# Token lists and gathered tiles in place of sorted rows, in a two-layer attention and expert kernel

## The edit

Each token's expert is now chosen in the first layer's turns, batch by batch: twelve small operations of VectorE (`choose`), one exponential of ScalarE, a running count on GpSimd (`add_up`) and two small products (`rank_tokens`). GpSimd writes only the token's number, into a list per expert in DRAM (`place`). The normalised rows are written unsorted, once per batch (`write_rows`). After the first layer a table of tiles is made, the lists are gathered and turned, and each tile's rows are gathered by an indirect transfer twelve steps ahead of the tile (`gather_tile`).

The transfers of a stack are split in two (twelve become twenty-four). The second layer's projections of batches 2 to 7 come half a turn earlier. A tile's chain takes 14 steps, not 6, and the first tile comes 24 steps earlier. The expert rows are read back, and seven batches are gated and written, during the last attention turn; the last batch's gate is prepared ahead of its attention rows and written in two halves.

```diff
-STACK_IN = 2 * PARTS * 16
+STACK_IN = 4 * PARTS * 16
...
+EARLY = 2
 Q_AT, V_AT = (5, 7, 9), 13
...
+LATE_Q_AT, LATE_SUM_AT, LATE_STACK_AT = (16, 18, 21), (24, 25), 3
...
-FIRST_TILE, LAST_TILE = STEPS + 26, STEPS * B - 10
-FETCH_FROM = 21
-TX, TH, TM, TY = 0, 2, 4, 6
+FIRST_TILE, LAST_TILE = STEPS + 2, STEPS * (B - 1) - 4
+TABLE_AT, LISTS_AT, FLOAT_AT, TURN_LISTS_AT, FETCH_FROM = 14, 20, 23, 25, 30
+GATHER, TX, TH, PRE, TANH, TM, TY, TADD, SEND, WEIGHTS = -12, 0, 3, 4, 5, 7, 9, 10, 14, 12
+Y_AT, Y_TANH_AT = 8, 10
...
-                    for r, part in enumerate(order):
-                        sp.dma_start(dst[FD * r:FD * r + FD, GH * g:GH * g + GH, :], parts[:, i, part, g, :])\
-                            .then_inc(stack1_in[g].sem, 16)
+                    for half in range(2):
+                        for r, part in enumerate(order):
+                            sp.dma_start(dst[FD * r:FD * r + FD, GH * g + 4 * half:GH * g + 4 * half + 4, :],
+                                         parts[64 * half:64 * half + 64, i, part, g, :]).then_inc(stack1_in[g].sem, 16)
...
+            def write_rows(b):
+                wait_for(sp, rows_done, b, NB - 1)
+                sp.dma_start(rows.rearrange("(b n p) d -> b p n d", n=NB, p=P)[b], row_out).then_inc(rows_written, 16)
...
+            def load_y(b):
+
+                if b == 0:
+                    for i in range(IN_RING):
+                        sp.wait_ge(tile_out_done[i], 16 * len(range(i, TILES, IN_RING)))
+                    wait_for(sp, scores_done, B - 2, STEPS - 1)
+                sp.dma_start(y[b], expert_out.rearrange("(b n p) d -> b p n d", n=NB, p=P)[b]).then_inc(batch_in[b], 16)
...
+            def rank_tokens(b):
+
+                bank = take("rk", b, 0)
+                wait_for(pe, cum_step, b, NB - 1)
+                pe.wait_ge(before_done, 3)
+                pe.matmul(bank[:, 0:NB * E], before[:], onehot[:, NB * b:NB * b + NB].rearrange("p n e -> p (n e)"),
+                          start=True, stop=False, skip_group_check=True)
+                last = pe.matmul(bank[:, 0:NB * E], ones[:], cum[:, b % 2].rearrange("p n e -> p (n e)"), start=False,
+                                 stop=True, skip_group_check=True)
...
-            def route_choice():
...
-            def route_scan(n):
...
-            def row_to_sort(n):
...
+            def finish_last():
+
+                b, half = B - 1, NB // 2
+                bank = misc_wait(dve, "s", b, 0).rearrange("p (n d) -> p n d", n=NB)
+                dve.wait_ge(last_ready, 3)
+                for part in range(2):
+                    rows_now = slice(half * part, half * (part + 1))
+                    nc.vector.tensor_tensor(y_tanh[:, b, rows_now], bank[:, rows_now], y_tanh[:, b, rows_now], ALU.mult)\
+                        .then_inc(last_ready, 1)
+                    dve.wait_ge(last_ready, 4 + part)
+                    nc.vector.tensor_tensor(x_all[:, b, rows_now], x_all[:, b, rows_now], y_tanh[:, b, rows_now], ALU.add)\
+                        .then_inc(last_done, 1)
...
-            for b in range(B):
-                combine(b)
...
+            def place(n):
+
+                wait_for(pool, choice, n // NB, PLACED_OP)
+                if n == 0:
+                    pool.wait_ge(filled, 16)
+                g.indirect_dma_start(token_list, bass.IndirectOffsetOnAxis(ap=pos[:, n:n + 1], axis=0),
+                                     token[:, n:n + 1], None).then_inc(listed, 16)
...
-                g.indirect_dma_start(sorted_rows, bass.IndirectOffsetOnAxis(ap=pos[:, n:n + 1], axis=0),
-                                     to_sort[:, n % SRING], None).then_inc(sorted_in[n % SRING], 16)
...
+                g.indirect_dma_start(tile_in[:, k % IN_RING], None, rows,
+                                     bass.IndirectOffsetOnAxis(ap=tile_tok[:, k:k + 1], axis=0),
+                                     bounds_check=B * T - 1, oob_is_err=False).then_inc(tile_in_done[k % IN_RING], 16)
```

## The computation

```python
# layer 0, xn = layernorm(x)
A = (q @ k.T)**2 * causal                  # 16 heads of 16 features, values of 8
s = (A @ v) / (A.sum(-1) + 1e-5) @ Wo      # the chunked recurrence sums to this
g = (silu(xn @ Wg.T) * (xn @ Wu.T)) @ Wd.T # hidden width 384

# layer 1, xn = layernorm(x)
q, k = rope(xn @ Wqa @ Wqb), rope(...)     # 16 heads of 8, 4 key heads
s = softmax(causal(q @ k.T / sqrt(8))) @ v @ Wout + bout
xr = xn * rsqrt(mean(xn**2) + 1e-6) * rms_w
scores = softmax(xr @ gate_w.T); e = argmax(scores)   # 8 experts
g = max(scores) * (silu(xr @ W1[e] + b1[e]) @ W2[e] + b2[e])
```

## Baseline

| | before |
|---|---|
| median of 3 runs | 931.74 us (931.08 to 933.99) |
| profiled execution, its own time | 933.6 us |
| span of its profile | 931.8 us |
| PE busy | 762.5 us (82%) |
| DVE, ACT, POOL busy | 556.9, 467.5, 426.9 us |
| mean granted TensorE clock | 0.914 |

### Profiler output for the unedited kernel

One profiled execution on the slowest core, in us unless ns is written; L12 is line 12 of the kernel. 1 busy time (PEld: TensorE's weight loads), 2 busy tenths in 40 slices (PEclk: granted clock), 3 DMA queues, 4 the chain that ended last, 5 costly groups with the idle time before them and its releaser, 6 DMA issues.

```text
span 931.8 us, 15977 instructions
## 1 busy us (share of the span) xinstructions
PE 762.5 (82%) x5531; PEld 385.9 (41%) x5531; DVE 556.9 (60%) x1335; ACT 467.5 (50%) x912; POOL 426.9 (46%) x601
## 2 busy tenths in 40 slices
PE   3488898999999998788768858989898989888860
PEld 1224343434343443344333425555555555454430
DVE  4234636353535343367879847778887876775326
ACT  1366666666666655511344434555545544554651
POOL 4454444444444344435456843544545353423325
PEclk9689999999999999895778879999999988999975
DMA  3996955555555555326022153252534324222133
GB/s 80 123 156 74 183 69 69 69 69 69 69 68 68 68 70 68 43 99 152 4 40 51 36 131 103 66 119 75 106 124 96 104 69 100 93 96 93 65 91 90
DMA packets 78256, 79.69 MB, mean 86 GB/s; under 512 B 9511, under 2 KB 70929, under 8 KB 78176
## 3 DMA queue, kind: packets, MB, share of 16 engines
q1 hardware_dynamic: 75040, 73.66, 42.2%
q0 software_dynamic: 2272, 4.22, 1.6%
q10 hardware_dynamic: 864, 0.79, 0.8%
HBM read 13.37 MB, written 9.34 MB: 24 GB/s over the span
## 4 chain that ended last, share of the span: by engine, by line
PE 52%; DVE 15%; issue 11%; POOL 9%; ACT 8%; SPq 3%; DMA 1%; ACTq 0%; POOLq 0%; DVEq 0%
PE av_er L771 8%; PE ring_mr_pv L990 6%; PE ring_mr_pv L755 6%; DVE ffn_stack L1573 4%; PE misc L1044 4%; PE misc L1036 4%; PE av_er L971 3%; PE misc L809 3%; PE misc L796 3%; PE ring_mr_pv L949 3%; PE misc L817 2%; PE ring_mr_pv L945 2%; ACT squares_experts L1093 2%; DVE parts_rows L1612 2%; SPq L676 2%
## 5 line engine op out<-in xcount | busy, mean ns | idle before, releaser
L1093 ACT ACTIVATE squares_experts<-ring_mr_pv 128x512 f32<-128x512 f32 x320 | 186.4, 602 | 150.3 <-PE ring_mr_pv L755 147.2
L1197 ACT ACTIVATE q_stack_probs<-av_er 128x512 f32<-128x512 f32 x320 | 174.7, 592 | 90.1 <-PE av_er L971 88.9
L1573 DVE TENSOR_REDUCE ffn_stack<-ring_mr_pv 128x1 f32<-128x512 f32 (+3 forms) x352 | 206.7, 633 | 18.8 <-PE ring_mr_pv L949 16.7
L1748 POOL TENSOR_SCALAR_AFFINE_SELECT squares_experts<-squares_experts 128x640 f32<-128x640 f32 (+2 forms) x192 | 86.6, 483 | 194.0 <-ACT squares_experts L1093 194.0
L755 PE MATMUL ring_mr_pv<-q_stack_probs,k_stack_tiles 96*128 96x512 bf16 (+3 forms) x512 | 118.7, 308 | 11.6 <-DMA q_stack_probs<-parts_rows 11.6
L945 PE MATMUL ring_mr_pv<-mask,ident_b 64*128 64x128 bf16 (+2 forms) x704 | 111.2, 259 | 9.6 <-DVE ffn_stack L1573 8.1
L1845 POOL TENSOR_SCALAR_AFFINE_SELECT q_stack_probs<-q_stack_probs 128x512 f32<-128x512 f32 x128 | 82.7, 672 | 66.2 <-ACT q_stack_probs L1197 65.7
L771 PE MATMUL av_er<-squares_experts,v_ones_stack 128*32 128x512 f32 (+3 forms) x1024 | 98.8, 459 | 6.1 <-POOL squares_experts L1748 6.1
L1870 POOL DMA_INDIRECT expert_out<-sg_tile_out,squares_experts x39 | 39.4, 1011 | 134.4 <-DVE sg_tile_out L1628 132.7
L755 PEld LDWEIGHTS ring_mr_pv<-q_stack_probs,k_stack_tiles 96*128 96x128 bf16 x512 | 42.1, 100 | 118.0 <-ACT squares_experts L1093 52.8
L809 PE MATMUL misc<-xnT_tanh,ffn_stack 128*128 128x512 f32 x96 | 52.3, 626 | 15.7 <-DVE ffn_stack L1298 13.8
(11 more groups left out here) (209 smaller groups left out, 1389.4 us busy)
## 6 DMA issues: line engine op xcount, KB each, us to landing
k_stack_tiles<-squares_experts SPq DMA_DIRECT2D x39, 578.0 KB, 3.3
q_stack_probs<-parts_rows SPq DMA_DIRECT2D x96, 128.0 KB, 4.6
k_stack_tiles<-parts_rows SPq DMA_DIRECT2D x90, 128.0 KB, 6.8
sorted_rows<-nobody SPq DMA_DIRECT2D x1, 2515.5 KB, 21.2
squares_experts<-sorted_rows SPq DMA_DIRECT2D x39, 64.5 KB, 3.1
prep_project<-prep_project SPq DMA_DIRECT2D x36, 64.0 KB
ffn_stack<-prep_project SPq DMA_DIRECT2D x36, 64.0 KB
x_all<-L_attn_hidden_states SPq DMA_DIRECT2D x8, 256.0 KB, 9.4
```

Of the source, the lines that this page charges most:

```text
L1093: nc.scalar.activation(squares[:, c % 2, slot], ring[:, n % RING], ACT.Square)\
L1197: nc.scalar.activation(probs[:, u % 2, group_at(n)].rearrange("p h q -> p (h q)"), er[:, n % ER], ACT.Exp, scale=EXP_SCALE).then_inc(exp_d ...
L1573: nc.vector.tensor_reduce(maxima[:, i, h0:h0 + heads], mr[:, (MB * b + n) % MR, 0:heads * keys].rearrange("p (h k) -> p h k", h=heads), AX ...
L1748: g.affine_select(out=view, in_=view, compare_op=ALU.is_ge, fill=0.0, base=0, pattern=pattern, channel_multiplier=-1).then_inc(masked1.sem, 1)
```

## A guess before measuring

The prediction took two stretches, routing with sorting and the end after the last product, as not bound by TensorE. It summed 931.7 - 28 (routing) - 21 (end) - 5 (chain) + 13 (costs) = 891 us, range 858 to 913.

## Measured

Run time went down by 5.1%.

| | before | after |
|---|---|---|
| median of 4 runs | 931.89 us (931.08 to 933.99) | 884.95 us (882.59 to 886.16) |
| span of the profiled execution | 931.8 us | 884.4 us |

The ratio is 0.949 (95% interval 0.9465 to 0.9515), 47 us less. The head of the page after the change: TensorE does the same work in a shorter span, and GpSimd has 54 us more to do.

A forecast was written before the change was run, and what follows sets the result against it.

The forecast's parts named there:

- the end: Behind TensorE's last product: gating of seven batches moves into the last attention turn, so about 21 of 27 us go.
- the chain's spacing: In the tile chain of the attention turns: closer spacing was to save 5 us.
- Routing out of the attention turns: Routing and sorting, 442.7 to 559.2 us, move into the first layer's turns: 28 us saved, an estimate.
- the tiles' earlier start: Tiles start 24 steps earlier in the attention turns; named with the routing move, without a size of its own.
- ScalarE's wait and the gathers: ScalarE's wait on the first gated batch and 39 gathers on GpSimd: 5 us added together.
- Twice as many stack transfers: First-layer stacks: twelve transfers become twenty-four; 8 us added for this and routing's small operations together.
- routing's small operations: Small operations of the routing moved into the first layer's turns; cost within the 8 us shared with the stack transfers.
- Barely fits: Issuing a stack's twenty-four transfers takes some 15.3 of the 20.7 us between two stacks; with landing this barely fits.
- The rival: Stack transfers land 3.5 us late in each of sixteen half turns, 56 us, ending at about 934 us; slower: chance 0.05.

## Looking back

### Why the prediction was right in the sum and wrong in its terms

The sum, 891 us in a range of 858 to 913, held the 884.95 us, but its terms erred in both directions, and it is in part luck that they cancelled: some 27 us too little for the new order in the attention turns stand against some 6 us too much for the end (21 less 5 forecast, 10.1 measured) and 13.9 us for list writes that had no term.

**The main cause** of the 47 us is the new order inside the attention turns: the second layer's projections earlier (their products by 29 of a turn's 40 steps, more than the half turn that the change names) and the tile chain spread over 14 steps. With both put back the kernel took 916.63 us, 31.7 us more. The prediction gave the chain's spacing 5 us, called it closer where it is wider, and gave the projections nothing. That is the step that failed. Put back alone, the short chain cost 8.8 us, known to some 4 us, and the projections on top of it 22.9 us; the projections alone were not put back. In the five steady turns the two explain the whole gain: 260.5 us after, 282.9 before, 281.9 with both put back.

The loss sits in steps 5 to 14 of a turn, which took 18.7 us before and 14.6 after: there the last block of the batch behind is divided, turned and projected, and the old place added three products, VectorE's rotations and GpSimd's splitting. Busy time in steps 5 to 9 of the five turns, their length summed first, then each engine's sum and its mean for one turn: before, after, and with both put back.

```profile
sum 52.34, PE 46.80 PEld 26.23 DVE 43.63 ACT 20.62 POOL 9.97; mean PE 9.36 PEld 5.25 DVE 8.73 ACT 4.12 POOL 1.99
...
sum 39.65, PE 36.70 PEld 24.14 DVE 34.35 ACT 19.55 POOL 15.46; mean PE 7.34 PEld 4.83 DVE 6.87 ACT 3.91 POOL 3.09
...
sum 52.38, PE 47.89 PEld 27.36 DVE 40.77 ACT 21.36 POOL 16.59; mean PE 9.58 PEld 5.47 DVE 8.15 ACT 4.27 POOL 3.32
```

One turn's 10.5 us became 7.9, with TensorE busy for 9.4 and 7.3 us of them and VectorE for 8.7 and 6.9. GpSimd was busy for 2.0 us before, so its row of splitting, which comes from step 12 on, does not fill these steps. Which of TensorE and VectorE sets their length was not tried. Lowered clock goes with the loss: 17.1 us at 1.2 GHz in the five turns before, none after, 20.5 us with both put back. At half clock that is at most half of it, some 9 us (an estimate), and before the change none of it lay in steps 5 to 9; whether it is cause or effect was not separated.

**Routing out of the attention turns, 28 us forecast.** Turns 0 and 1 became 20.9 us shorter, but half of that is the new order again: with chain and projections put back they took 114.5 us, between the 104.0 after and the 124.9 before. And they carry more tiles than before: with the tiles at their old steps (and the gating behind the last turn) they took 94.4 us, and the kernel 890.97 us, against 895.05 us with the gating put back alone. So the tiles' earlier start, which the prediction counted among the savings, saved nothing by itself. That routing left these turns fits what they gained, but no run put routing back into them. The size left out what the move costs in the first layer.

**The end, 21 us forecast, 5 us set against it for ScalarE's wait and the gathers.** Behind the last product 22.2 us went, as said. But with the gating put back behind the last turn the kernel took only 10.1 us more (895.05 us): the last turn, 42.4 us without the gating, takes 56.0 us with it. The wait of ScalarE was foreseen with about the right size (5.5 us measured; the 5 us were to cover the gathers too); that TensorE's clock falls to 1.2 GHz in it and stays there for 41 us was not.

**Twice as many stack transfers, 8 us forecast with routing's small operations.** "Barely fits" was right for the issue time (0.63 us for a transfer, whole or half, so 15.2 us for a stack of 24, where the prediction wrote 15.3), but two causes were taken as one. The first layer took 19.8 us more, against 8.6 us won by an earlier first score. With whole transfers the first score came 7.3 us later, the first layer took 370.0 us and the kernel 876.16 us, 8.8 us less: the split is a loss. With list writes that write nothing it took 871.09 us, 13.9 us less: behind GpSimd's scattered writes of 4 bytes a stack's packets take up to 8.8 us, and the last write kept the gathering of the lists waiting for 11.6 us. The prediction did not price their transfers at all. In the first layer 2.7 us more of TensorE's waits are for stacks; a stop of 5.7 us in its fourth turn, which is gone without the writes, has no releaser that the profile names, so the way from the writes to that stop is open. The two work together: with whole transfers the list writes still made single packets take up to 8.3 us, but the turns with them stayed at 44.6 to 46.6 us, save the last, and that stop is gone too; that twelve issues leave more slack may be the reason, which is not shown. The last turn is 3.8 us longer than before and stays so with whole transfers or without the writes (54.8, 55.6 and 54.6 us, 51.0 before): there TensorE's longest wait for GpSimd's masks is 7.1 us in all three and was 3.7 us, which fits GpSimd's added work, though no run took that away.

**The rival** (stacks late by 3.5 us in all sixteen half turns, 934 us) did not come about. Its sum was off too: 56 us on top of 891 us are 947 us, or 939 us if they replace the 8 us; 934 us leaves out all 13 us of costs. The first four turns of the first layer were 0.9 to 7.4 us longer than before, the next three within 0.5 us, and the last 3.8 us.

Taken as additive, which was not tried, 31.7 + 10.1 - 8.8 leaves 14 us of the 47 for the rest, above all for routing moved into the first layer, already charged with 13.9 us for its list writes.

### What to carry to other kernels

Where engines run fixed orders, look at the time of each fifth or eighth of a turn before pricing a reordering: moving work from long steps to other ones gave more here (31.7 us) than taking the visible serial end away (10.1 us). A step moved under another stage has to be priced with that stage's own time, waits and clock. Before splitting transfers, multiply the count by the issue time of one, and keep scattered small writes away from transfers that something waits for.

### What the runs showed of the hardware

- Issuing a transfer on SP took about 0.63 us whether it had 64 or 128 packets of 1 KB.
- With the stacks in half transfers the DMA engines were busy for 0.36 of the first layer, with the same bytes in whole ones for 0.69, and that was the faster kernel. A 1 KB packet of a stack took 0.045 us in the one and 0.14 us in the other (means of the second turn). The view of busy time for the first layer with whole transfers (length, PE, PEld, DVE, ACT, POOL, clock, DMA share, GB/s):

```profile
35.20:405.20 370.00, 326.35 (x2274) 154.60 (x2273) 178.81 (x594) 220.03 (x417) 205.52 (x369) 0.97 0.69 78
```

- Four list writes, 512 numbers of 4 bytes, were followed by some 14 us in which the DMA engines' busy share was up to 0.9 in a slice and the rate under 50 GB/s in nearly all. The page "DMA: Bandwidth & Descriptors" of the Trainium skill, section "Specifications", says that transfers under 512 bytes are done as read-modify-write; no run here shows that it is this which takes the time.
